# A two-layer gated graph network on one core: a computed order of the engines' steps, mixing as (1 - z) n + z v, and three layer-2 blocks placed in the last phase

## What was changed

Four things. (1) The list of steps comes from a walk (`order_steps`) that lets every step start as soon as what it needs has ended and its engine is free, by modelled lengths; SIGMOID is split into one step for r and one for z, and turns may come behind the next row's gates. (2) Mixing is (1 - z) n + z v: ScalarE makes 1 - z as a second sigmoid of the negated argument, GpSimd makes z v, and VectorE has two operations where it had three. (3) The E blocks (0,1), (0,2) and (1,3) leave phases 3 and 4 and join the last phase, which then has 13 E blocks and one H. (4) x and the output are laid out so that a partition's 2 KB are contiguous. The core of the diff:

```diff
-PHASES = ["OOOOOOOD", "OOHOOOODS", "OOHOSOODS", "OSHOSEOEODS", "OSHSOESEODS", "OSHSESEOSEEDS", "OSHSESESESEDS",
-          "ESHSESESESEDSES", "EEEEHEEEEEE"]
+PHASES = ["OOOOOOOD", "OOHOOOODS", "OOHOSOODS", "OSHOSOODS", "OSHSOSEODS", "OSHSESEOSEEDS", "OSHSESESESEDS",
+          "ESHSESESESEDSES", "EEEEEHEEEEEEEE"]

 EARLY = [[], [], [],
-         [(0, 1, "rz"), (0, 2, "rz")],
-         [(1, 2, "rz"), (1, 3, "rz")],
+         [],
+         [(1, 2, "rz")],
          [(0, 3, "rz"), (0, 4, "rz"), (2, 3, "n"), (2, 4, "n")],
          [(1, 4, "rz"), (1, 5, "rz"), (3, 4, "n"), (3, 5, "n")],
          [(0, 5, "open"), (2, 5, "rz"), (2, 6, "rz"), (4, 5, "n"), (4, 6, "n"), (0, 6, "rz")],
-         [(1, 6, "open"), (3, 6, "shared"), (1, 7, "open"), (3, 7, "shared"), (5, 6, "shared"), (5, 7, "shared"),
-          (0, 7, "open"), (2, 7, "shared"), (4, 7, "open"), (6, 7, "shared")]]
+         [(1, 3, "open"), (1, 6, "open"), (3, 6, "shared"), (1, 7, "open"), (3, 7, "shared"), (5, 6, "shared"), (5, 7, "shared"),
+          (0, 1, "open"), (0, 2, "open"), (0, 7, "open"), (2, 7, "shared"), (4, 7, "open"), (6, 7, "shared")]]
 LAST_H = "open"


-QUARTER, SHARED_QUARTER, GATES_LENGTH = 1.72, 3.43, 2.6
-SUM_LENGTH = (2.0, 3.4)
-
-(FLUSH, OPEN, ROW_SUM, V_COPY, GATES, SIGMOID, PRE_TANH, TANH, MIX, RELU, TURN, KEEP, NORM, SCALE) = range(14)
+QUARTER, SHARED_QUARTER, LOAD, LANDING, HANDOVER = 1.72, 3.43, 2.49, 2.0, 0.08
+LENGTH = dict(SIDE=1.2, ODD=1.2, SAVE=1.2, V=1.3, SIG_R=0.7, SIG_Z=1.4, TANH=0.75, RELU=0.65, KEEP=0.65,
+              FLUSH=2.8, CLOSE=2.8, OPEN=1.4, SUM=1.4, PRE=1.5, MIX=1.45, NORM=1.35, VAR=0.85, LAST=4.6,
+              NEXT_X=0.8, KEEP_V=1.1, CENTER=2.4, ROOT=3.8, GATES=2.75, TURN=0.75)
+ENGINE = dict(GATES="PE", TURN="PE", SIDE="ACT", ODD="ACT", SAVE="ACT", V="ACT", SIG_R="ACT", SIG_Z="ACT", TANH="ACT",
+              RELU="ACT", KEEP="ACT", FLUSH="DVE", CLOSE="DVE", OPEN="DVE", SUM="DVE", PRE="DVE", MIX="DVE", NORM="DVE",
+              VAR="DVE", LAST="DVE", NEXT_X="POOL", KEEP_V="POOL", CENTER="POOL", ROOT="POOL")
...
+    return blocks, groups, rows, order_steps(blocks, groups, rows)
+def order_steps(blocks, groups, rows):
+    n_quarters = NQ * len(blocks)
+    ring_used = [NQ * b.w + k for b in blocks if b.load is not None for k in range(NQ)]
+    held_used = {b.row: NQ * b.w for b in blocks if b.kind == "H"}
+    needs = {}
+    def add(name, what, *on):
+        needs[name, what.index] = list(on)
+    def end_of(row):
+        return (("quarter", row.end - 1),)
+    by_group = {row.group: row for row in rows if row.layer}
+    for g in groups:
+        done = [(("quarter", NQ * (g.last_w + 1) - 1),)]
+        if g.index:
+            before = by_group.get(g.index - 1)
+            done += [(("CLOSE", before.index) if before else ("FLUSH", g.index - 1),)]
+        add("SIDE", g, *done)
+        if not g.closing:
+            add("FLUSH", g, done[0], (("SIDE", g.index), -1.2), *done[1:])
+    for row in rows:
+        i, l1 = row.index, row.layer == 0
+        two = [(("GATES", i - 2),)] if i > 1 else []
+        one = lambda name, *late: [((name, i - 1), *late)] if i and (name, i - 1) in needs else []
+        if l1:
+            add("ODD", row, (("quarter", row.open_end - 1),), *two, *one("ODD"))
+            add("OPEN", row, (("ODD", i), -0.6), *one("OPEN"))
+            if row.q:
+                add("SAVE", row, end_of(row), *one("SAVE"))
+                add("SUM", row, end_of(row), (("OPEN", i),), *one("SUM"))
+            add("V", row, *two, *one("V"), *([(("NEXT_X", i - 1), 2.0)] if i else []))
+        else:
+            add("CLOSE", row, end_of(row), (("SIDE", row.group), -1.2), *two, *one("CLOSE"))
+            add("V", row, *two, (("RELU", row.q),), *one("V"))
+        summed = ("CLOSE", i) if row.layer else ("SUM" if row.q else "OPEN", i)
+        flushed = [(("FLUSH", g.index),) for g in groups if l1 and g.pair in ("rz", "n") and NQ * (g.last_w + 1) <= row.end]
+        add("GATES", row, (summed,), (("V", i),), *flushed, *one("SIG_Z"), *one("PRE"), *one("GATES"),
+            *([(("KEEP", min(i, NB) - 1),)] if i else []),
+            *([(("NORM", i - 2), -0.6)] if i > NB + 1 else []))
+        add("SIG_R", row, (("GATES", i), -1.85), *one("PRE"), *one("SIG_R"))
+        add("PRE", row, (("GATES", i), -0.95), (("SIG_R", i),), *one("TANH"), *one("PRE"))
+        add("SIG_Z", row, (("GATES", i),), *one("MIX"), *one("SIG_Z"))
+        add("KEEP_V", row, (("SIG_Z", i), -0.7), *one("KEEP_V"))
+        add("TANH", row, (("PRE", i),), *one("MIX"), *one("TANH"))
+        add("MIX", row, (("TANH", i),), (("KEEP_V", i), -0.7), *one("MIX"),
+            *([(("RELU", i - 1),)] if 0 < i <= NB else []), *([(("TURN", i - 1),)] if i > NB else []))
+        if l1:
+            add("RELU", row, (("MIX", i),), *one("RELU"))
+            add("TURN", row, (("RELU", i),), *one("TURN"))
+            add("KEEP", row, (("TURN", i),), *one("KEEP"))
+            if row.q + 1 < NB:
+                add("NEXT_X", row, (("KEEP_V", i),), (("V", i),), *one("NEXT_X"))
+        else:
+            add("TURN", row, (("MIX", i),), (("SIG_Z", i),), *one("TURN"))
+            add("NORM", row, (("TURN", i),), *one("NORM"))
+            if row is rows[-1]:
+                add("LAST", row, (("NORM", i),))
+            else:
+                add("CENTER", row, (("NORM", i),), *one("CENTER"))
+                add("VAR", row, (("CENTER", i),), *one("VAR"))
+                add("ROOT", row, (("VAR", i),), *one("ROOT"))
     for b in blocks:
+        first = []
+        if b.kind in "SHE":
+            first.append((("KEEP", b.chunk),))
+        if b.kind in "OD" and b.first:
+            first += [(("OPEN", row.index),) for row in rows if row.layer == 0 and row.open_end <= NQ * b.w]
+            first += [(("FLUSH", g.index),) for g in groups if g.pair == "open" and g.last_w < b.w]
+        if b.kind == "S" and b.first:
+            first += [((name, row.index),) for row in rows if row.layer == 0 and 0 < row.q < b.row for name in ("SUM", "SAVE")]
+        if b.kind in "HE" and b.first:
+            g = groups[b.group]
+            if g.before is not None:
+                first.append((("CLOSE", by_group[g.before].index) if groups[g.before].closing else ("FLUSH", g.before),))
+            gated = [row.index for row in rows if row.layer == 0 and row.end <= NQ * b.w]
+            if g.pair == "rz":
+                first += [(("SIG_Z", i),) for i in gated]
+            if g.pair == "n":
+                first += [(("KEEP", i),) for i in gated]
+            if g.pair == "open":
+                first += [(("OPEN", i),) for i in gated]
+            if g.pair == "shared":
+                first += [((name, i),) for i in gated if i for name in ("SUM", "SAVE")]
         for k in range(NQ):
-            at += SHARED_QUARTER if b.kind == "S" else QUARTER
-            ends.append(at)
-
-    def boundary(time):
-        n = 0
-        while n < len(ends) and ends[n] < time:
-            n += 1
-        return n, (ends[n] if n < len(ends) else time)
-
+            needs["quarter", NQ * b.w + k] = first if k == 0 else []
...
+    end = {}
+    free = dict(PE=7.0, ACT=0.0, DVE=0.0, POOL=0.0)
     steps = []
+    waiting = [step for step in needs if step[0] != "quarter"]
+    load_free, q = 1.3, 0
+    landed = {}
+    gated = turned = 0
+    def load(n):
+        nonlocal load_free
+        if n in landed:
+            return landed[n]
+        b = blocks[n // NQ]
+        k = n % NQ
+        if b.kind == "H":
+            return 0.0
+        was = None
+        if b.kind == "D":
+            was = held_used.get(b.row - 1)
+            was = None if was is None else was + k
+        elif NQ * b.load + k >= RING:
+            was = ring_used[NQ * b.load + k - RING]
+        load_free = max(load_free, 0.0 if was is None else end["quarter", was]) + LOAD
+        landed[n] = load_free + LANDING
+        return landed[n]
+    def can_go(step):
+        at = 0.0
+        for on in needs[step]:
+            if on[0] not in end:
+                return None
+            at = max(at, end[on[0]] + HANDOVER + (on[1] if len(on) > 1 else 0.0))
+        if step[0] == "GATES" and turned > NB:
+            if ("NORM", turned - 1) not in end:
+                return None
+            at = max(at, end["NORM", turned - 1] - 2.5)
+        if step[0] == "TURN" and rows[step[1]].layer:
+            if ("SIG_Z", gated - 1) not in end:
+                return None
+            at = max(at, end["SIG_Z", gated - 1] + HANDOVER)
+        return at
+    while waiting or q < n_quarters:
+        best = None
+        if q < n_quarters:
+            at = can_go(("quarter", q))
+            if at is not None:
+                best = (max(at, free["PE"], load(q)), 1, ("quarter", q))
+        for step in waiting:
+            at = can_go(step)
+            if at is not None:
+                at = max(at, free[ENGINE[step[0]]])
+                if best is None or (at, 0) < best[:2]:
```

(182 more changed lines are left out.)

10 lines of the change are left out of this document (4 added, 6 removed).

## The program it belongs to

```python
def _ggc(x, adj, W, wih, whh, bih, bhh):
    m = adj @ (x @ W)
    gi = m @ wih.T + bih
    gh = x @ whh.T + bhh
    i_r, i_z, i_n = jnp.split(gi, 3, axis=-1)
    h_r, h_z, h_n = jnp.split(gh, 3, axis=-1)
    r = jax.nn.sigmoid(i_r + h_r)
    z = jax.nn.sigmoid(i_z + h_z)
    n = jnp.tanh(i_n + r * h_n)
    return (1.0 - z) * n + z * x
h = jax.nn.relu(_ggc(x, adj, W1, wih1, whh1, bih1, bhh1))          # x: 8192 x 64
y = jax.nn.relu(_ggc(h, adj, W2, wih2, whh2, bih2, bhh2))
out = _layernorm(x + y, axis=-1)
```

## Baseline

| what | before |
|---|---|
| median of three runs | 1024.82 us |
| the profiled execution: its time, its span | 1024.38 us, 1022.6 us |
| TensorE busy | 956.7 us (94%) |
| VectorE, ScalarE, GpSimd busy | 164.7, 110.8, 52.1 us |
| moved by DMA, mean rate over the span | 393.08 MB, 384 GB/s |
| rate in most slices of the span while loads run | 420 to 422 GB/s |
| TensorE waits for ring loads, in all | 30.8 us, 33 times |
| TensorE's turns wait for the mixed row, in all | 16.0 us, 5 times, the longest 7.5 us |

### One profiled run, no edit

One profiled execution on the slowest core, in us unless ns is written; L12 is line 12 of the kernel. 1 busy time (PEld: TensorE's weight loads), 2 busy tenths in 40 slices (PEclk: granted clock), 3 DMA queues, 4 the chain that ended last, 5 costly groups with the idle time before them and its releaser, 6 DMA issues.

```text
span 1022.6 us, 10093 instructions
## 1 busy us (share of the span) xinstructions
PE 956.7 (94%) x4420; PEld 314.9 (31%) x4420; DVE 164.7 (16%) x244; ACT 110.8 (11%) x179; POOL 52.1 (5%) x67
## 2 busy tenths in 40 slices
PE   5777988999999999999999999999999999999962
PEld 1112323333333333333333333333333333333320
DVE  0000100200110111011101111011220101225766
ACT  1000200200100010001000010000210000122331
POOL 2000000000000000000000000000000000003435
PEclk9999999999999999999999999999999999999986
DMA  9999999999999999999899998999969999999901
GB/s 363 417 416 421 420 421 421 420 422 420 420 421 420 420 419 377 410 420 421 343 386 416 420 421 348 384 404 423 422 274 361 407 406 420 421 421 385 391 11 41
DMA packets 56908, 393.08 MB, mean 384 GB/s; under 512 B 6400, under 2 KB 8736, under 8 KB 9760
## 3 DMA queue, kind: packets, MB, share of 16 engines
q1 hardware_dynamic: 55440, 388.26, 92.5%
q0 software_dynamic: 1424, 4.17, 1.1%
HBM read 390.31 MB, written 2.10 MB: 384 GB/s over the span
## 4 chain that ended last, share of the span: by engine, by line
PE 78%; DMA 17%; DVE 2%; ACT 1%; SPq 1%; issue 1%; POOL 0%; POOLq 0%; ACTq 0%; DVEq 0%
PE shared_acc L558 37%; PE open_acc L549 16%; DMA ring<-adj_t 15%; PE ni_acc L549 4%; PE nh_acc L549 4%; PE shared_acc L549 4%; PE r_acc L549 3%; PE z_acc L549 3%; DMA held<-adj_t 2%; PE ni_acc L630 2%; PE z_acc L636 2%; PE r_acc L627 2%; SPq L278 1%; PE z_acc L651 1%; PE ni_acc L651 1%
## 5 line engine op out<-in xcount | busy, mean ns | idle before, releaser
L558 PE MATMUL shared_acc<-ring,xr 128*64 128x512 f32 x896 | 390.2, 592 | 2.0 <-DMA ring<-adj_t 2.0
L558 PE MATMUL shared_acc<-ring,hr 128*64 128x512 f32 x896 | 390.3, 593 | 0.0
L549 PE MATMUL open_acc<-ring,xr 128*64 128x512 f32 x896 | 207.2, 603 | 33.0 <-DMA ring<-adj_t 30.8
L558 PEld LDWEIGHTS shared_acc<-ring,xr 128*64 128x64 f32 x896 | 122.1, 137 | 253.7 <-issue 253.1
L558 PEld LDWEIGHTS shared_acc<-ring,hr 128*64 128x64 f32 x896 | 122.1, 137 | 0.0
L549 PEld LDWEIGHTS open_acc<-ring,xr 128*64 128x64 f32 x896 | 63.1, 138 | 170.6 <-issue 123.9
L549 PE MATMUL open_acc<-held,xr 128*64 128x512 f32 x256 | 58.1, 596 | 4.9 <-DMA held<-adj_t 4.9
L549 PE MATMUL r_acc<-ring,hr 128*64 128x512 f32 x176 | 45.2, 592 | 0.0
L549 PE MATMUL z_acc<-ring,hr 128*64 128x512 f32 x176 | 45.2, 592 | 0.0
L401 DVE TENSOR_TENSOR gate_in<-open_acc,gate_in 64x512 f32<-64x512 f32 x16 | 10.2, 678 | 213.8 <-ACT gate_in L311 213.8
L549 PE MATMUL shared_acc<-ring,hr 128*64 128x512 f32 x192 | 43.0, 594 | 0.0
(11 more groups left out here) (84 smaller groups left out, 512.7 us busy)
## 6 DMA issues: line engine op xcount, KB each, us to landing
ring<-adj_t SPq DMA_DIRECT2D x336, 1024.0 KB, 15.9
held<-adj_t SPq DMA_DIRECT2D x32, 1024.0 KB, 17.7
xr<-x_rows SPq DMA_DIRECT2D x8, 256.0 KB, 20.9
x_keep<-x_pack POOLq DMA_DIRECT2D x8, 256.0 KB, 6.4
out<-part POOLq DMA_DIRECT2D x7, 256.0 KB, 2.8
out<-part SPq DMA_DIRECT2D x1, 256.0 KB, 2.2
part<-wih_t POOLq DMA_DIRECT2D x2, 48.0 KB, 7.2
w_gate<-whh_t POOLq DMA_DIRECT2D x2, 48.0 KB, 7.1
```

Of the source, the lines that this page charges most:

```text
L549: done = pe.matmul(acc[h][own(t), :], rows_of[:, b.chunk, TQ * k + t, :], tile_of(b, k, t, h), start=first, stop=last)
L558: done = pe.matmul(shared_acc[h][own(z), :], rows_of[:, b.chunk, TQ * k + t, :], tile_of(b, k, t, h), start=first, stop=last)
```

## On the chip

The edit saved 1.5% of the run time.

The changed kernel takes 1009.86 us (median of four runs, 1008.29 to 1010.10) beside 1024.78 us for the kernel before: a ratio of 0.9853 with a 95% interval of 0.9835 to 0.987, so it is faster by 15 us or 1.5%.

A forecast was written before the change was run, and what follows sets the result against it. TensorE was taken to bound the kernel from 220 us; last block's end at 988 plus 21.6 us behind it gave 1009.6 us of span, with 1.8 us of profiled time beyond the span 1011 us, between 1004 and 1019.

The forecast's parts named there:

- Moving three blocks saves at most 1 to 2 us where they were: In the stretches losing the blocks: TensorE is busy 94.41 of 95 and 108.82 of 110 us, so little is saved.
- Rows 2 and 4 pass their gates beside the last blocks: End of last phase: with three more blocks and the new list, only one row stays behind the last block.
- The last block ends at 988: End of the block work: 982.2 us before, plus 7 for steps moved ahead, less 1, gives 988.
- The two gates and a turn: Ahead of the last block's end: two gates of 3.1 us and a turn of 0.7 us, put at 7 us.
- Closing 2.9 us: Behind the last block: closing the one row left takes 2.9 us, as from 985.38 to 988.33 before.
- The last gates take 4.7 us, as before: Behind the last block: the remaining row's gates take 4.7 us, as from 1002.86 to 1007.58 before.
- From there 15 us less 1 us for the shorter mixing: From the last gates to the span's end: 15 us as before, less about 1 us for the shorter mixing.
- Loads keep up in the last phase: Last phase: loads need 105 us, against some 115 us for 14 blocks and six rows' gates.
- The way to a slower kernel: Last phase from near 869: empty ring, 13 loads until 999, list stalling TensorE some 10 us; about 1032 us, slower 0.05.
- The sum: Whole span: 988 us to the last block's end plus 21.6 us behind it, 1009.6 us.

## Afterwards

### Why the prediction was right, and which of its terms were mis-sized

The prediction was 1011 us, between 1004 and 1019, and faster; the kernel took 1009.86. The main cause of the outcome is the one that it named: before, the gates (three small products on TensorE), mixing and norms of rows 2, 4 and 6 of layer 2 ran one after another behind the last block, 40.4 us from the last block's end to the end of the span; after, only row 6 is left there and it takes 20.1 us. Two runs show what removed the line of rows. The walked list (each step placed where its inputs are ready and its engine is free) put into the kernel before by itself gave 1011.50 us (13.2 us faster), with 20.2 us behind the last block. The moved blocks put into the kernel before by themselves gave 1014.94 us (9.8 us faster), with 29.9 us behind it. They work on the same 20 us, so they don't add: with the list in place, putting the blocks back cost only 1.7 us (1011.58 us).

Step by step:

- *Moving three blocks saves at most 1 to 2 us where they were, as TensorE is full there.* Right: TensorE's idle time ahead of 925 us fell from 39.9 to 38.1 us (the windows' lengths less their busy time), and the blocks were worth 1.7 us beside the list. Without the list they also give the rows room at the end, 9.8 us in all.
- *Rows 2 and 4 pass their gates beside the last blocks, given the blocks' room and the new list.* Right in what happens (gates at 969.35 and 979.93 us, last block over at 986.4), but the room wasn't needed: the list alone does it.
- *The last block ends at 988.* It ended at 986.4. The two gates and a turn (a transpose on TensorE) ahead of it were put at 7 us; a gates step holds up the quarters for 2.9 us (979.93 to 982.82) instead of 3.1, the idle time removed was 1.8 us instead of 1, and two waits of 0.26 us for mixed rows are gone as well.
- *Closing 2.9 us.* It took 3.3 us until the gates began (986.4 to 989.7), of which 0.3 us is the closing sum that ran beside a GpSimd instruction.
- *The last gates take 4.7 us, as before.* This is the term that depends on the execution: 3.1 us in the profiled one (989.72 to 992.83), with the clock at 1.00 behind a wait of 2.49 us. With the old block order put back, behind the same wait of 2.49 us, the clock fell inside these gates and they took 4.6 us; with the old mixing put back they took 3.1 us in one profiled execution and 4.75 us in another, both behind a wait of 2.10 us. Before, TensorE stood idle for 7.5 us ahead of row 2's turn, and the first products of row 4's gates behind it took 1.98 us where they take 1.03.
- *From there 15 us less 1 us for the shorter mixing.* It took 13.7 us (992.83 to 1006.5), but the 1 us for the mixing is the step that failed, and that the term came out is luck. With the old mixing put back into the changed kernel the span was the same 1006.5 us and the median 1008.4 to 1008.5 us against 1009.7 to 1009.9. One VectorE operation of 0.7 us fell away, and the prediction put what replaces it at nothing: the second sigmoid holds up the tanh by 0.57 us, so that the wait for the last mixed row is only 0.37 us shorter, and GpSimd's new multiplication puts off the last gates by 0.29 us. What did shorten the end, with either mixing, is shown below the list.
- *Loads keep up in the last phase.* Right: TensorE's waits for ring loads went from 30.8 to 30.2 us, and from 315 us up to 925 us it has no idle time at all. The way to a slower kernel, an empty ring (the buffer that the loads fill) at the start of the last phase, didn't occur: the phase began at 860.5 us and not near 869, it took 126 us and not some 115, with eight gates steps in it and not six, and TensorE waited for no load there.

The instruction that shortened the end is a small one on VectorE in the last row's norm. It stands behind a GpSimd scaling of the row ahead in these two lines of the kernel before:

```profile
1014.00 1.04 POOL L524 TENSOR_TENSOR part<-part,stats 128x512 f32<-128x512 f32 x1
1014.04 1.03 DVE L453 TENSOR_SCALAR stats<-stats 128x8 f32<-128x8 f32 x1
```

In the changed kernel that scaling is over (997.14 to 998.18) when the same instruction starts:

```profile
998.93 0.17 DVE L597 TENSOR_SCALAR stats<-stats 128x8 f32<-128x8 f32 x1
```

That is 0.9 us less. With the old mixing put back, and with the walked list alone, it takes 0.17 us too.

The sum was 1009.6 us of span, against 1006.5 us in the profile and 1008.0 to 1008.3 us in the other three executions of that comparison. Of the 3.1 us to the profile, 1.6 are the last block's earlier end and 1.6 the last gates at full clock; the longer closing (0.4 us) and the shorter end (0.3 us) nearly cancel. That the median still came within 1.2 us of the forecast is in part luck: in those other three executions something made the span 1.5 to 1.8 us longer, most likely the clock in the last gates, which their times suggest and no trace of them shows.

### What to carry to other kernels

Work that stands in line behind the last large matmul costs its full length: count the small steps left there, and find out whether the data or only the order of the instruction stream kept them from running earlier. Here the order did: fixed spacings of some 14 us between gates, for rows that completed one block (about 7 us) apart. Two changes that clear the same line of work must be timed apart, since their gains overlap, and work taken off one engine must be priced on the engine that gets it: here a second sigmoid stood ahead of the tanh (0.57 us), and a multiplication moved to GpSimd made one VectorE instruction longer, from 0.17 to 0.96 us, and put off a GpSimd scaling, beside which a pair of them took 1.71 us instead of 1.40.

### What the runs showed of the hardware

- A VectorE TENSOR_SCALAR on 128x8 took 0.96 us instead of 0.17 when it started 0.35 us into a GpSimd multiplication of 128x512, and ended within 0.03 us of it. In the kernel before, one that started 0.04 us into a GpSimd scaling of 128x512 took 1.03 us and again ended 0.03 us behind it.
- A GpSimd power on 128x8 took 1.67 us with VectorE idle (from 1001.57 us) and 2.05 us beside VectorE's additions and multiplications of 128x512 (from 985.19 us), which took their usual 0.69 us.
- TensorE's granted clock fell in the middle of a gates step after 2.10 us of idle time, with TensorE busy for 1.75 of the 4 us before: single matmuls went from 0.59 to 1.06 us, and the step from 3.1 to 4.75 us, most of the 2.3 us by which that execution's span was longer. In another execution of the same kernel, behind the same wait of 2.10 us, the clock stayed at 1.00. The Trainium skill, page "TensorE: Matmul & The Clock Gate", section "What's actually happening", has two rates, 1.2 and 2.4 GHz; the trace agrees, as the mean of 0.62 over 990 to 993 us is a stretch that lies partly at each.
- A wait's label may hide its cause: the 2.49 us ahead of the last gates carry "issue" as their releaser, while the closing sum on VectorE ends at 989.62 us, 0.10 us before the gates begin.
